# The order in which GpSimd issues its indirect gathers of window rows

## What was changed

GpSimd's loop of the second stage goes over single sets. In each step it issues the gather of cached rows of set w and then the gather of new rows of set w - 3; `expand` follows every second step. Before, each step issued the new rows of two sets, whose cached rows had been issued in the step before, and then the cached rows of the next two sets. The work and the waits inside `old_rows` and `new_rows` are the same.

```diff
+BEHIND = 3
...
-            for n in range(NT):
-                w = RING + 2 * n
-                for k in (w - 2, w - 1):
-                    if RING <= k < NW:
-                        new_rows(k)
-                for k in (w, w + 1):
-                    if k < NW:
-                        old_rows(k)
-                wait(pool, s_l2, n - 1)
-                expand(wbd2[n % 2], mix[:, n, :], s_w23)
+            for w in range(RING, NW + RING):
+                if w < NW:
+                    old_rows(w)
+                if RING <= w - BEHIND < NW:
+                    new_rows(w - BEHIND)
+                n = (w - RING) // 2
+                if (w - RING) % 2 == 1:
+                    wait(pool, s_l2, n - 1)
+                    expand(wbd2[n % 2], mix[:, n, :], s_w23)
```

## The program it belongs to

```python
x = x + einsum('bct,bcd->bdt', x, w0[cond])            # a mix chosen per item, of 200
# layer 1: 8 heads, 4 groups of keys and values, head size 32
q, k, v = x @ Wq.T, x @ Wk.T, x @ Wv.T
q, k = rope(rms(q), pos), rope(rms(k), pos)            # pos = kv_len + 0..31
k_blocks[blk, :, off, :] = k                           # new rows go into the paged cache
v_blocks[blk, :, off, :] = v                           # (blocks of 16 positions, by a table)
k_all, v_all = k_blocks[block_tables], v_blocks[block_tables]
p = softmax(where(in_window_of_128, q k_all / 16, -inf))
x = x + (p @ v_all) @ Wo.T
x = x + einsum('bct,bcd->bdt', x, w2[subject])         # one of 8
x = x + einsum('bct,bcd->bdt', x, w3[subject]) + bias[subject]
```

## Baseline

| quantity | value |
|---|---|
| median of 3 runs | 456.22 us (452.36 to 459.69) |
| profiled execution, its own time | 456.68 us |
| span of the profile | 454.9 us |
| PE / PEld / DVE busy | 367.7 / 246.9 / 285.3 us |
| ACT / POOL busy | 248.0 / 208.6 us |
| granted clock of TensorE, mean | 0.932 of full |
| largest share of the chain that ended last | DMA win<-cache,widx 30% |

### One profiled run, no edit

One profiled execution on the slowest core, in us unless ns is written; L12 is line 12 of the kernel. 1 busy time (PEld: TensorE's weight loads), 2 busy tenths in 40 slices (PEclk: granted clock), 3 DMA queues, 4 the chain that ended last, 5 costly groups with the idle time before them and its releaser, 6 DMA issues.

```text
span 454.9 us, 15970 instructions
## 1 busy us (share of the span) xinstructions
PE 367.7 (81%) x6026; PEld 246.9 (54%) x6026; DVE 285.3 (63%) x1021; ACT 248.0 (55%) x912; POOL 208.6 (46%) x239
## 2 busy tenths in 40 slices
PE   1409899999979698897688888788986898888785
PEld 0205466665534476566465566565664665656564
DVE  4870999899990385575455457545664566665473
ACT  3854477777732665564454447544474544744461
POOL 3213556568735454455444455444554554444200
PEclk9999999999999698898988889978998889998699
DMA  7999606012212955556656456654666456656320
GB/s 236 417 350 364 198 35 174 31 46 64 84 55 81 173 127 135 135 140 143 132 122 146 109 124 158 147 128 105 137 159 152 99 138 139 158 145 124 84 60 26
DMA packets 71068, 63.44 MB, mean 139 GB/s; under 512 B 28283, under 2 KB 63147, under 8 KB 70480
## 3 DMA queue, kind: packets, MB, share of 16 engines
q0 software_dynamic: 20608, 31.64, 26.7%
q1 hardware_dynamic: 47600, 27.43, 23.4%
q10 hardware_dynamic: 2784, 3.35, 2.3%
HBM read 58.02 MB, written 15.76 MB: 162 GB/s over the span
## 4 chain that ended last, share of the span: by engine, by line
DMA 36%; issue 13%; PE 10%; POOL 8%; DVE 1%; POOLq 1%; ACT 0%; DVEq 0%
DMA win<-cache,widx 30%; POOL win L351 6%; DMA win<-fresh,widx 5%; PE banks L859 3%; PE banks L875 2%; PE banks L891 2%; POOL win L344 2%; PE banks L840 1%; DVE work L628 1%; PE banks L850 1%; PE banks L884 1%; DMA fresh<-work,toki 1%; POOLq L344 0%; POOLq L351 0%; POOL fresh L373 0%
## 5 line engine op out<-in xcount | busy, mean ns | idle before, releaser
L351 POOL DMA_INDIRECT win<-fresh,widx x64 | 67.6, 1056 | 121.6 <-DMA win<-cache,widx 106.0
L722 ACT ACTIVATE work<-work 128x176 f32<-128x176 f32 x256 | 109.5, 431 | 0.9 <-DVE work L597 0.8
L628 DVE COPY work<-banks 96x1024 f32<-96x1024 f32 x64 | 78.1, 1220 | 37.3 <-PE banks L859 37.2
L714 ACT COPY work<-banks 128x352 f32<-128x352 f32 x64 | 28.7, 449 | 123.2 <-PE banks L840 113.0
L597 DVE CUSTOM_DVE_ANT_0 work<-banks,masks 128x176 f32<-128x176 f32 x256 | 71.3, 334 | 15.0 <-PE banks L850 14.7
L344 POOL DMA_INDIRECT win<-cache,widx x64 | 67.1, 1048 | 26.6 <-issue 19.1
L859 PE MATMUL banks<-cst,work 128*96 128x128 f32 x512 | 78.4, 303 | 0.0
L840 PE MATMUL banks<-cst,win 88*128 88x88 f32 x256 | 33.4, 255 | 38.8 <-DMA win<-fresh,widx 37.9
L859 PEld LDWEIGHTS banks<-cst,work 128*96 128x96 f32 x512 | 61.7, 139 | 4.9 <-issue 2.1
L811 PE MATMUL banks<-wqkv_sb,work 128*128 128x512 f32 x128 | 60.9, 598 | 0.0
L840 PEld LDWEIGHTS banks<-cst,win 88*128 88x128 f32 x256 | 23.7, 146 | 57.2 <-issue 56.1
(11 more groups left out here) (136 smaller groups left out, 506.2 us busy)
## 6 DMA issues: line engine op xcount, KB each, us to landing
work<-win SPq DMA_DIRECT2D x256, 48.0 KB
fresh<-win SPq DMA_DIRECT2D x2, 2048.0 KB, 9.4
out<-work SPq DMA_DIRECT2D x32, 128.0 KB
xall<-x SPq DMA_DIRECT2D x2, 1024.0 KB, 14.1
fresh<-work ACTq DMA_DIRECT2D x1, 2048.0 KB, 27.0
xall<-x SPq DMA_DIRECT2D x1, 2048.0 KB, 19.7
d_w<-xmix SPq DMA_DIRECT2D x2, 512.0 KB, 4.3
win<-cache,widx POOLq DMA_INDIRECT x64, 5.4
```

The lines of the kernel that those rows point to most:

```text
L351: pool.indirect_dma_start(out=win[0:WP, r].rearrange("p o e -> p (o e)"), out_offset=None, in_=partv[1], in_offset=bass.IndirectOffsetOnAx ...
L628: v.tensor_copy(pts[0:PR, (j // GSZ) % 2, j % GSZ].rearrange("p (r k) -> p r k", r=2), pspt[0:PR]).then_inc(s_pc, 1)
L722: e = a.activation(p, p, ACT.Exp, bias=nmax[u % SRING][:, g:g + 1], scale=-1.0, accum_out=rsum[n % 2][:, G * h + g:G * h + g + 1])
```

## Timing with the edit

Change in run time: +2.0%.

The changed kernel takes 461.80 us (median of 4 runs, 460.09 to 463.66) against 454.29 us before (4 runs, 450.32 to 459.69): a ratio of 1.0196, 95% interval 1.0099 to 1.0293. The ratio compares only fast runs, those within 1.5% of the fastest of the same kernel, so the slowest run before (459.69 us) is not in it. The change makes the kernel slower, by 1 to 3%; whether by more than 2% is open. The profiled execution took 460.09 us, its span is 458.3 us.

What follows compares the result with a forecast made beforehand. The prediction took GpSimd's wait for cached rows to bound the second stage, with TensorE the next limit at 8.2 us a tile. Over 28 looped tiles, 28 x (9.3 - 8.2) = 31 us less gives 425 us, between 408 and 443.

Steps and rivals of the forecast that it cites:

- GpSimd is paced by its wait for cached rows before: Second stage, GpSimd's loop: waits mid-step for cached rows to land, 74.5 us in about 20 tiles; 9.31 us per step.
- Four issues and a product cost GpSimd near 6 us a tile: GpSimd's step of two sets: four issues of 1.05 us, gaps of 0.3 us, one 0.41 us product, near 6 us.
- The landing of some 5 us hides behind other issues: Cached rows in the second stage: a landing of some 5 us is hidden behind issues of the sets between.
- GpSimd no longer sets the pace, and the next limit is TensorE at 8.2 us a tile: Second stage after the change: TensorE, busy 7.7 us of a 9.3 us tile, becomes the limit; estimate 8.2 us a tile.
- The strongest way to the other side: GpSimd's queue: new rows wait behind cached gathers needing slots; time stays at 455 us; chance 0.12 for within 2%.
- DMA has room; the first stage and the drain are unchanged: DMA, busy 0.56 to 0.59, has room; the first stage and the drain after the last set keep their time.

## Afterwards

### Why the prediction was wrong

The main cause: GpSimd issues in order, and in the new order a gather of new rows stands behind a cached gather that waits for a slot. The slot is released by value transfers that stand, on SyncE, behind an output store waiting for a finished tile; and the new rows so held up are those of the set only four places past the one whose keys TensorE transposes in that tile's last step. Turns of this loop took 18.9 to 20.1 us for two tiles, and GpSimd's waits for value transfers came to 72.4 us in 188 us. With the output stores alone issued two sets later, and GpSimd's new order kept, the kernel took 427.9 us (0.9453 of the time before, interval 0.9362 to 0.9545) instead of 461.8.

- *GpSimd is paced by its wait for cached rows before.* Right. Those 74.5 us of waits between 225 and 413 us are gone after the change; with the stores later in the old order they remained (59.4 us between 225 and 380, 59.8 before) and the time stayed within 0.7%. The 9.3 us a tile was read from one step; the mean of 22 was 9.44.
- *Four issues and a product cost GpSimd near 6 us a tile.* Right: 5.55 us, from 285.05 to 290.60 us in the trace after, with only gaps of some 0.30 us inside.
- *The landing of some 5 us hides behind other issues.* Right. After the change no gather of new rows waited for cached rows between 225 and 413 us, and interleaving did not slow the gathers: new rows landed in a median of 5.4 us after against 5.6 us before.
- *GpSimd no longer sets the pace, and the next limit is TensorE at 8.2 us a tile.* This is the step that failed. The prediction counted only GpSimd's own work, near 6 us a tile, and in its sum put the wait of the cached gathers for a free slot at nothing. That wait came to 72.4 us between 225 and 413 us; it held up the new rows behind it, so that TensorE waited 33.2 us for them instead of 25.2, and a tile took 9.75 us instead of 9.44. The 8.2 us itself was well sized for a kernel without that wait: with new rows two sets behind instead of three, and nothing else changed, a tile took 8.15 us and the kernel 421.8 us, close to the 425 us that were forecast for the change.
- *The strongest way to the other side: new rows queue behind cached gathers that wait for a slot, copied out only behind an earlier store; 455 us.* This is what happened, a little dearer, 461.8 us. Its chance was put too low. The trace before gave little sign of it: between 225 and 413 us no cached gather waited for value transfers, and the 40 of them were held up 13.3 us in all, by issue alone. That is slack of the old order, where seven sets lay between the keys that let a tile finish and the first new rows held up by its store. The change cut the seven to four and the slack was gone.
- *DMA has room; the first stage and the drain are unchanged.* DMA had room: its busy share rose to 0.68 with new rows two sets behind. The first finished tile came at 167.3 us against 168.3 before, but the last four tiles took 24.6 us instead of 29.7, which in the profiled executions gave back part of the loss.
- *How far the lag matters.* With new rows two, three and four sets behind, five, four and three sets lie between the keys that finish a tile and the keys that its store holds up; a tile took 8.15, 9.75 and 11.4 us, and the kernel 421.8, 461.8 and 501.1 us.

The Trainium skill, "PSUM — Partial Sum Buffer", section "Engine vs sequencer instructions", says that GpSimd's queue is strictly first in, first out. The trace agrees: a gather of new rows went out some 0.30 us after the end of the cached gather in front of it, also where that one had waited over 5 us. "DMA: Bandwidth & Descriptors" of the Trainium skill, section "Issuing engines are not separate DMA queues", says that issuing from several engines saves only the issuing time, usually small against the transfer. The trace agrees on the sizes: one issue on SyncE took 0.58 us at its shortest and 0.60 at the median, and a value transfer 2.1 to 6.1 us to land; no run here moved transfers to another engine. The 34 us that later stores gave, on the same engine, came from the wait in front of the issues.

### What to carry to other kernels

When a wait on an in-order engine is hidden by moving work ahead, look at what now stands behind the next wait in that queue and how soon it is needed: count the buffers between the event that ends the wait and the consumer of the work behind it, and compare that many steps with the length of the whole loop. A ring that made no one wait may have had its slack from the very order that is being changed. Stores that wait for the end of the pipeline should not stand in one queue ahead of transfers that free buffers at its start, least of all where those buffers are needed soon: moving the stores gave 34 us with four sets of slack and 4.4 us with seven.

### What the runs showed of the hardware

TensorE's granted clock, as a mean over 225 to 375 us, was 0.84 with new rows four sets behind, 0.89 before, 0.90 after and 0.97 with new rows two sets behind; with the stores later it was 0.92 in the new order and 0.94 in the old one. It did not simply follow TensorE's busy time: 0.94 was granted at 121.9 of 150 us busy, 0.89 at 125.5. With new rows four sets behind, the keys of a set (L840, four transposes) took 0.82 us after each of the seven longest waits for new rows, 3.6 to 6.5 us, and 0.49 to 0.50 us otherwise (225 to 380 us); behind one of these waits the granted clock was 0.58 (320.6 to 327 us), near the lower of its two levels, 1.2 of 2.4 GHz. So a long wait cost TensorE a second time. In the changed kernel, with shorter waits, it was mixed: 0.50 us behind a wait of 3.67 us, 0.82 behind one of 0.76. How much of the time between the kernels is the clock's was not separated.

A value transfer of 48 KB took 2.1 to 6.1 us to land (median 3.3 us) in the changed kernel, and the turns of its loop that were read took 18.9, 19.5 and 20.1 us.
